# An attention kernel with separate instruction orders for even and odd steps, PV groups side by side, and score products placed by a table

## The edit

`KEY_ORDER` becomes another permutation. `PV_AT` becomes two tuples, one for each parity, in which more groups share a place and so follow each other with nothing between. Score unit `m` gets its place from a new tuple `SU_AT`, which is close to `m` but puts two units at some places and none at others. `AT` becomes two tables, and the places of the stages of the projection, gate and finish work move, as do those at the start (`BETWEEN`) and the order of the last ones (`LEFT_FINISH`). No instruction's shape and no buffer changes.

```diff
-KEY_ORDER = (1, 5, 6, 4, 0, 2, 7, 3)
+KEY_ORDER = (3, 6, 4, 5, 0, 2, 7, 1)
...
-PV_AT = (7, 11, 15, 19, 23, 27, 30, 31, 35, 38, 40, 40)
+PV_AT = ((9, 14, 17, 17, 22, 27, 30, 30, 36, 37, 40, 40), (7, 16, 18, 18, 25, 30, 30, 30, 35, 40, 40, 40))
+SU_AT = (1, 1, 2, 3, 4, 5, 6, 7, 8, 9, 10, 11, 12, 13, 13, 15, 16, 17, 18, 18, 20, 21, 22, 23, 24, 25, 26, 27, 28, 29, 30, 32, 32, 35, 35, 36, 37, 37, 38)
...
-PREPARE = {'norm': 1, 'fill xt': 4, 'read xt': 3, 'scan': 10, 'fill q': 12, 'read q': 13, 'mid q': 13, 'low q': 16, 'fill k': 16, 'read k': 18, 'mid k': 16, 'low k': 25, 'split': 13, 'scale': 26, 'fill v': 42, 'read v': 42, 'fill suf': 57, 'read suf': 58}
-FFN = {'halve': 20, 'near': 27, 'far': 28, 'fill ffn': 61, 'read ffn': 61, 'tanh': 62, 'gate': 63}
-FINISH = {'divide': 48, 'times': 55, 'fill ot': 64, 'read ot': 63, 'fill y': 66, 'read y': 66, 'add': 66, 'store': 65}
-AT = {'max 0': 2, 'fill out 0': 6, 'read out 0': 7, 'fill rows 0': 9, 'read rows 0': 8, 'v': 19, 'fill rows 1': 32, 'read rows 1': 31, 'fill out 1': 33, 'read out 1': 32, 'weight 0': 8, 'weight 1': 30, 'parts 0': 3, 'parts 1': 26, 'load 1': 0, 'load 0': 36}
+PREPARE = {'norm': 1, 'fill xt': 4, 'read xt': 4, 'scan': 12, 'fill q': 12, 'read q': 13, 'mid q': 18, 'low q': 20, 'fill k': 16, 'read k': 16, 'mid k': 21, 'low k': 26, 'split': 24, 'scale': 29, 'fill v': 42, 'read v': 42, 'fill suf': 51, 'read suf': 56}
+FFN = {'halve': 21, 'near': 27, 'far': 31, 'fill ffn': 59, 'read ffn': 59, 'tanh': 62, 'gate': 62}
+FINISH = {'divide': 35, 'times': 55, 'fill ot': 63, 'read ot': 63, 'fill y': 66, 'read y': 65, 'add': 68, 'store': 74}
+AT = ({'max 0': 2, 'fill out 0': 7, 'read out 0': 6, 'fill rows 0': 10, 'read rows 0': 10, 'v': 19, 'fill rows 1': 30, 'read rows 1': 31, 'fill out 1': 33, 'read out 1': 38, 'weight 0': 12, 'weight 1': 29, 'parts 0': 2, 'parts 1': 27, 'load 1': 4, 'load 0': 32}, {'max 0': 4, 'fill out 0': 6, 'read out 0': 6, 'fill rows 0': 10, 'read rows 0': 9, 'v': 18, 'fill rows 1': 31, 'read rows 1': 31, 'fill out 1': 34, 'read out 1': 34, 'weight 0': 4, 'weight 1': 29, 'parts 0': 1, 'parts 1': 27, 'load 1': 3, 'load 0': 31})
...
-                if PV_AT[m] == n + back * NAU:
+                if PV_AT[(parity + back) % 2][m] == n + back * NAU:
...
     for n in range(NAU):
         order.append((0, "AU", n))
-        order.append((1, "SU", n))
-        if n == HALF1 - 1:
-            order.append((1, "MAX", 1))
+        for m in range(NSU):
+            if SU_AT[m] == n:
+                order.append((1, "SU", m))
+                if m == HALF1 - 1:
+                    order.append((1, "MAX", 1))
         products(n)
```

More of the change, by code:

```diff
@@ L139 @@
 SBANKS, STBANKS = 3, 3
-PV_AT = (7, 11, 15, 19, 23, 27, 30, 31, 35, 38, 40, 40)
-assert all(at > units[-1] for at, units in zip(PV_AT, PV_UNITS))
+PV_AT = ((9, 14, 17, 17, 22, 27, 30, 30, 36, 37, 40, 40), (7, 16, 18, 18, 25, 30, 30, 30, 35, 40, 40, 40))
+SU_AT = (1, 1, 2, 3, 4, 5, 6, 7, 8, 9, 10, 11, 12, 13, 13, 15, 16, 17, 18, 18, 20, 21, 22, 23, 24, 25, 26, 27, 28, 29, 30, 32, 32, 35, 35, 36, 37, 37, 38)
+assert all(at > units[-1] for ats in PV_AT for at, units in zip(ats, PV_UNITS))
 DIAG_DONE = [n for n, u in enumerate(SU) if u[0]][1::2]
@@ L147 @@
 DIAG_AFTER = {min(n + DIAG_DELAY, (HALF1 if n < HALF1 else NSU) - 1): k for k, n in enumerate(DIAG_DONE)}
-LAST_FINISH = {35: ["divide", "times"], 36: ["fill ot"], 37: ["read ot"]}
-LEFT_FINISH = [("divide", 1), ("times", 1), ("fill y", 0), ("read y", 0), ("fill ot", 1), ("read ot", 1), ("add", 0), ("store", 0),
-               ("fill y", 1), ("read y", 1), ("add", 1), ("store", 1)]
-PREPARE = {'norm': 1, 'fill xt': 4, 'read xt': 3, 'scan': 10, 'fill q': 12, 'read q': 13, 'mid q': 13, 'low q': 16, 'fill k': 16, 'read k': 18, 'mid k': 16, 'low k': 25, 'split': 13, 'scale': 26, 'fill v': 42, 'read v': 42, 'fill suf': 57, 'read suf': 58}
@@ L159 @@
-FFN = {'halve': 20, 'near': 27, 'far': 28, 'fill ffn': 61, 'read ffn': 61, 'tanh': 62, 'gate': 63}
-FINISH = {'divide': 48, 'times': 55, 'fill ot': 64, 'read ot': 63, 'fill y': 66, 'read y': 66, 'add': 66, 'store': 65}
-AT = {'max 0': 2, 'fill out 0': 6, 'read out 0': 7, 'fill rows 0': 9, 'read rows 0': 8, 'v': 19, 'fill rows 1': 32, 'read rows 1': 31, 'fill out 1': 33, 'read out 1': 32, 'weight 0': 8, 'weight 1': 30, 'parts 0': 3, 'parts 1': 26, 'load 1': 0, 'load 0': 36}
+LAST_FINISH = {35: ['divide', 'times'], 36: ['fill ot'], 37: ['read ot']}
@@ new lines @@
+LEFT_FINISH = [('divide', 1), ('times', 1), ('read ot', 1), ('store', 0), ('read y', 0), ('fill y', 0), ('add', 0), ('fill ot', 1), ('read y', 1), ('add', 1), ('fill y', 1), ('store', 1)]
+PREPARE = {'norm': 1, 'fill xt': 4, 'read xt': 4, 'scan': 12, 'fill q': 12, 'read q': 13, 'mid q': 18, 'low q': 20, 'fill k': 16, 'read k': 16, 'mid k': 21, 'low k': 26, 'split': 24, 'scale': 29, 'fill v': 42, 'read v': 42, 'fill suf': 51, 'read suf': 56}
+FFN = {'halve': 21, 'near': 27, 'far': 31, 'fill ffn': 59, 'read ffn': 59, 'tanh': 62, 'gate': 62}
@@ L164, in step_order @@
 def step_order(parity):
-    order = []
+    order, at = [], AT[parity]
     def products(n):
@@ L182, in step_order @@
         order.append((0, "AU", n))
-        order.append((1, "SU", n))
-        if n == HALF1 - 1:
-            order.append((1, "MAX", 1))
+        for m in range(NSU):
[3 more added lines that the diff above has]
+                    order.append((1, "MAX", 1))
         products(n)
-        if n == AT["max 0"]:
+        if n == at["max 0"]:
             order.append((0, "MAX", 0))
         for half in range(2):
-            if n == AT[f"weight {half}"]:
+            if n == at[f"weight {half}"]:
                 order.append((half, "WEIGHT", half))
-            if n == AT[f"parts {half}"]:
+            if n == at[f"parts {half}"]:
                 order.append((half, "PARTS", half))
@@ L195, in step_order @@
             for kind in ("FILL", "READ"):
-                if n == AT[f"{kind.lower()} {what} {half}"]:
+                if n == at[f"{kind.lower()} {what} {half}"]:
                     order.append((step, kind, what, half))
@@ L200, in step_order @@
         order += [(0, "FINISH", stage) for stage, at in FINISH.items() if at == n + parity * NAU]
-        if n == AT["v"]:
+        if n == at["v"]:
             order.append((1, "LOADV"))
         for half in range(2):
-            if n == AT[f"load {half}"]:
+            if n == at[f"load {half}"]:
                 order.append((2, "LOAD", half))
@@ L266 @@
 FIRST += [("SETUP", "measure", 2), ("SETUP", "statistics", 2)]
[L267 to L270, removed]
+BETWEEN = {('scan', 0): 1, ('fill v', 0): 2, ('read v', 0): 0, ('scale', 0): -1, ('fill suf', 0): 7, ('read suf', 0): 7, ('fill v', 1): 9, ('read v', 1): 8, ('scan', 1): 9, ('scale', 1): 15, ('fill suf', 1): 12, ('read suf', 1): 13}
 MEASURE = {(0, 0, 16): 3, (0, 1, 8): 4, (0, 1, 20): 5, (0, 1, 32): 6}
```

## The computation

```python
x  = L0_attn_x                                   # (4, 1024, 128), float32
xn = layernorm(x)                                # eps 1e-5, no weights
# attention: 16 heads of 8; one (8, 24) weight shared by all heads
xh = xn.reshape(4, 1024, 16, 8).transpose(0, 2, 1, 3)
q, k, v = split(einsum('bhce,ef->bhcf', xh, Wqkv) + bqkv, 3)
att  = einsum('bhqe,bhke->bhqk', q, k) / sqrt(8)
mask = tril(ones((1024, 1024)), k=-1)            # masked scores become 0, and stay in the softmax
att  = softmax(att * mask)
s = einsum('bhqk,bhke->bhqe', att, v)            # -> (4, 1024, 128)
s = s @ Wr + br
# gate: x clipped and rounded to fp8 and back, a 128 x 128 product, silu
x_dq = fp8(clip(xn / input_scale, -448, 448)) * input_scale
g = silu(einsum('bsi,oi->bso', x_dq, weight_fp8 * weight_scale) + bias)
return x + s * g
```

## Where the time went without the edit

| what | before |
| --- | --- |
| time of the profiled execution, its span | 576.25 us, 574.4 us |
| PE, DVE, ACT, POOL busy | 523.2, 472.4, 453.2, 335.4 us |
| granted TensorE clock, mean of the span | 0.967 |
| in 66 us of the middle (278 to 344 us): PE, DVE, ACT, POOL busy | 64.56, 57.60, 57.81, 44.03 us |
| the same stretch: granted clock | 1.00 |
| PE waits from 80 to 540 us, the two largest that name another engine | 2.7 us for ACT top_t L664 (15 times), 2.4 us for ACT probs L679 (3 times) |
| chain that ended last | PE 74%, ACT 10%, issue 7%, DVE 6% |
| its costliest lines | pv_ps L835 21%, s_ps L802 19%, st_ps L816 19% |

### One profiled run, no edit

One profiled execution on the slowest core, in us unless ns is written; L12 is line 12 of the kernel. 1 busy time (PEld: TensorE's weight loads), 2 busy tenths in 40 slices (PEclk: granted clock), 3 DMA queues, 4 the chain that ended last, 5 costly groups with the idle time before them and its releaser, 6 DMA issues.

```text
span 574.4 us, 12829 instructions
## 1 busy us (share of the span) xinstructions
PE 523.2 (91%) x4012; PEld 245.4 (43%) x4066; DVE 472.4 (82%) x862; ACT 453.2 (79%) x950; POOL 335.4 (58%) x688
## 2 busy tenths in 40 slices
PE   2557899998999999999999999999999999999894
PEld 1242435443354435453455435543454434443332
DVE  5789898988987998979987998889887899789524
ACT  1342698888988898889888898889887888788882
POOL 4353387266853586467756686468657555564651
PEclk9866799998999999999999999999999999999998
DMA  5493134030520343030610243031601202010000
GB/s 183 124 278 93 43 129 122 3 85 2 178 73 2 85 142 109 3 100 11 209 36 21 83 166 86 1 102 44 195 15 44 62 13 75 1 63 1 3 19 38
DMA packets 41300, 43.70 MB, mean 76 GB/s; under 512 B 2064, under 2 KB 39440, under 8 KB 41232
## 3 DMA queue, kind: packets, MB, share of 16 engines
q1 hardware_dynamic: 40944, 42.34, 24.7%
q10 hardware_dynamic: 288, 0.53, 0.3%
HBM read 21.50 MB, written 20.97 MB: 74 GB/s over the span
## 4 chain that ended last, share of the span: by engine, by line
PE 74%; ACT 10%; issue 7%; DVE 6%; POOL 1%; DMA 1%; POOLq 0%; ACTq 0%; DVEq 0%
PE pv_ps L835 21%; PE s_ps L802 19%; PE st_ps L816 19%; PE mix_ps L730 5%; ACT probs L679 5%; PE mix_ps L781 3%; DVE tops L1026 2%; PE mix_ps L744 2%; ACT diag L650 2%; ACT top_t L664 1%; PE mix_ps L775 1%; POOL probs L1183 1%; PE st_ps L744 1%; ACT sums_t L686 1%; PE mix_ps L764 1%
## 5 line engine op out<-in xcount | busy, mean ns | idle before, releaser
L679 ACT ACTIVATE probs<-st_ps 128x512 f32<-128x512 f32 (+2 forms) x624 | 318.5, 571 | 63.0 <-PE st_ps L816 54.7
L1026 DVE TENSOR_REDUCE tops<-s_ps 128x1 f32<-128x512 f32 (+4 forms) x496 | 293.5, 631 | 46.7 <-PE s_ps L802 41.3
L802 PE MATMUL s_ps<-k_op,q_op 96*128 96x128 bf16 (+3 forms) x1152 | 232.5, 280 | 17.6 <-DMA k_op<-split_dram 5.3
L816 PE MATMUL st_ps<-q_op,k_op 128*128 128x512 bf16 (+3 forms) x714 | 206.7, 326 | 3.6 <-ACT probs L679 3.0
L1183 POOL TENSOR_SCALAR_AFFINE_SELECT probs<-probs 128x128 f32<-128x128 f32 (+2 forms) x368 | 128.9, 368 | 88.9 <-ACT probs L679 87.3
L835 PE MATMUL pv_ps<-probs,v_op 128*32 128x512 f32 (+3 forms) x1536 | 160.6, 498 | 0.8 <-POOL probs L1183 0.6
L816 PEld LDWEIGHTS st_ps<-q_op,k_op 128*128 128x128 bf16 x768 | 69.3, 98 | 150.7 <-ACT probs L679 110.7
L802 PEld LDWEIGHTS s_ps<-k_op,q_op 96*128 96x128 bf16 x1152 | 98.4, 99 | 69.0 <-DVE tops L1026 21.1
L650 ACT ACTIVATE diag<-s_ps 128x512 f32<-128x512 f32 x128 | 77.5, 606 | 11.2 <-PE s_ps L802 11.2
L1035 DVE TENSOR_REDUCE tops<-diag 128x8 f32<-128x1024 f32 x64 | 77.5, 1210 | 0.7 <-POOL diag L1141 0.5
L1141 POOL TENSOR_SCALAR_AFFINE_SELECT diag<-diag 128x1024 f32<-128x1024 f32 x64 | 69.9, 1093 | 13.0 <-ACT diag L650 12.5
(11 more groups left out here) (111 smaller groups left out, 420.7 us busy)
## 6 DMA issues: line engine op xcount, KB each, us to landing
split_dram<-qk_p SPq DMA_DIRECT2D x36, 384.0 KB, 3.4
q_op<-split_dram SPq DMA_DIRECT2D x32, 288.0 KB
k_op<-split_dram SPq DMA_DIRECT2D x32, 288.0 KB
out<-y SPq DMA_DIRECT2D x8, 256.0 KB, 2.0
split_dram<-qk_p SPq DMA_DIRECT2D x6, 288.0 KB, 4.4
split_dram<-probs SPq DMA_DIRECT2D x6, 288.0 KB, 3.9
x_all<-x SPq DMA_DIRECT2D x3, 512.0 KB, 6.7
split_dram<-qk_p SPq DMA_DIRECT2D x6, 96.0 KB, 2.1
```

Of the source, the lines that this page charges most:

```text
L679: act.activation(probs[:, buffer(n, t, RING, NAU), 0:w], st_ps[:, buffer(n, t, STBANKS, NAU), 0:w], ACT.Exp, scale=SCALE)\
L802: mm = pe.matmul(s_ps[:, buffer(n, t, SBANKS, NSU), c * w:(c + 1) * w], q_op[0:MROW, t % OPS, h, P * i:P * (i + 1)], k_op[0:MROW, t % OPS, ...
L816: mm = pe.matmul(st_ps[:, buffer(n, t, STBANKS, NAU), c * nq:(c + 1) * nq], k_op[:, t % OPS, h, P * kb:P * (kb + 1)], q_op[:, t % OPS, h, ...
L1026: dve.tensor_reduce(tops[:, half, i % 4, heads[0]:heads[-1] + 1, slot], s_ps[:, buffer(n, t, SBANKS, NSU), 0:len(heads) * nk * P].rearrang ...
```

## Timing with the edit

Faster: a run takes 0.81% less time than it did.

| | before | after |
| --- | --- | --- |
| median of 11 runs each | 574.68 us (573.87 to 576.8) | 570.00 us (567.77 to 573.34) |
| ratio after to before | | 0.9919 (95%: 0.9898 to 0.994) |
| profiled execution, its span | 576.25 us, 574.4 us | 573.34 us, 571.6 us |
| PE, DVE, ACT, POOL busy | 523.2, 472.4, 453.2, 335.4 us | 519.5, 467.2, 455.5, 334.3 us |
| mean granted clock | 0.967 | 0.966 |

The account below looks back on a forecast made before the run. PE was taken to bound the steady state. From 574.4 us, 11 us saved at junctions and 2.5 us given back in waits gave 566 us, with 558 to 574 in 8 of 10 cases.

Parts of the forecast that it names:

- TensorE as the bound: Steady state: PE busy 64.56 of 66 us, so only PE time that disappears is gained while ACT and DVE stay fed.
- The price of a junction and their number: PV groups side by side: 0.15 us for leaving plus 0.10 for entering, about 0.25 each; 48 more junctions, 44 counted, 11 us.
- The last step: Step without score products beside it, paced by ACT; its four junctions were left out, making 44 x 0.25 = 11 us.
- What the clumps give back: Three PV groups in a row keep PE from feeding ACT and DVE about 2 us; waits return 2 to 3 us.
- Next to nothing from the other moved stages: Moved stages other than the PV groups: next to nothing given back, since most ride in slack.
- The strongest way to a slower kernel: Clumped PV groups and doubled score units cost 1 us a step, 16 in all: 579 us; slower by over 0.5%: 0.13.

## Looking back

### Why the prediction was right in direction and half right in size

**The main cause.** The kernel became 4.7 us faster, and what pays for it is that six more PV groups in each pair of steps now follow another PV group with nothing between. Each such junction spares TensorE the way out of one group and the way into the next. With the six opened again by a single place, and all else as changed, the kernel took 582.6 us in place of 570.0: 12.6 us for 48 junctions, 0.26 us each, what the opening does to TensorE's waits included. The kernel before took 574.7 us, so the rest of the change is a loss of 7.9 us without the junctions. In the trace a 512- and a 384-column group take 1.65 us side by side and 1.79 us apart, and a group is entered 0.31 us after a 512-column score product, where another product follows after 0.21 to 0.22. TensorEngine Tiling (Array Packing), section Key Properties, of the Trainium skill says that a change of tiling mode (not of the tile within a mode) drains the engine. The trace fits this in where the extra time stands, though it doesn't show a drain: the PV products use 128x32 tiles, and apart from them only the row products, 12 columns wide, are entered after 0.31 us; float32 fills of full width are entered 0.22 us after a 512-column score product, without the extra 0.10.

**TensorE as the bound: right.** The prediction took it that only TensorE time that disappears is gained. The engine was busy for 64.56 of 66 us in the middle, and with the junctions opened a pair of steps in the middle took 1.42 to 1.45 us more, which is close to the price of six (1.47).

**The price of a junction and their number: right.** It was predicted as 0.25 us and 48 junctions, 44 of them on the path, 11 us. By the starts in the trace it is 0.24 to 0.25 us, and opened they cost 12.6 us. The last step was left out of the sum, since ScalarE paces it; it took 0.45 us more with its four junctions opened.

**What the clumps give back: mis-sized.** The prediction allowed 2 to 3 us for waits. In the steady part, from the end of step 0 to the end of step 15, the seven pairs of steps should have become 7 x 1.47 = 10.3 us shorter and the last step not; the part went from 468.18 to 465.79 us, so 7.9 us came back. In a late pair the waits themselves show it: 0.68 us before and 1.73 us after, 0.16 us hidden in each shown wait included. They are of two kinds. While TensorE runs two or three PV groups in a row, ScalarE and VectorE run dry. Then, in even steps, ScalarE is late with the copy that frees `mix_ps` (0.76 us of wait in place of 0.18), and in odd steps VectorE is late with the score banks (0.20 to 0.40 us at a time, where from 80 to 540 us it had never held TensorE). Steps 1 and 2 lost the most, 2.6 us: the square root of the statistics stands there, for which ScalarE loads tables twice, 1.28 us each, and TensorE waited for it 3.0 us in place of 1.8. The prediction said where such waits would come from, but gave their size from no row; it had 12% of average slack, and slack averaged over a step says little about a stretch of 2 us.

**"Next to nothing from the other moved stages": wrong.** This is the step that failed most. With the new PV places alone the kernel took 588.7 us, 14 us slower than before, though it has every junction. The pairs of steps carried 3.7 us more of waits, as in one place where the old suffix fill stood right behind two PV groups and ScalarE got no product for 2.30 us. With the places of the fills, reads and other stages moved as well, and nothing else, the kernel went from 591.4 to 573.0 us (both with the new PV and score places and the old order of the key blocks): 18.4 us. The order of the key blocks brought another 3.0, and all of the gain in the steady part: with the old order that part took 468.25 us, as long as before. The places of the score units cost 2.7 us where the fills were the old ones (588.7 to 591.4) and made no difference in the changed kernel (570.4 us without them). Nor are the new places good in themselves: with the PV groups back where they were, the kernel took 589.3 us. So either half of the change is a loss of 14 to 15 us, and only together do they gain. The strongest way to a slower kernel that the prediction named, waits of about 1 us a step, is what happens without the moved fills: 14 us over, with 11 to 12 us saved, are about 26 us more of waits in 16 steps. That 570.0 us came out near the 566 predicted is in part luck: the waits after the clumps stayed as small as they did only because the moved stages took 18 us away, and the prediction had neither the large cost nor the large remedy.

**What stays open.** The steady part explains 2.4 of the 4.7 us. The rest lies at the start and the end. In the two profiled executions the start was 2.1 us shorter and the end 1.7 us longer. The end differs by a store that took 3.8 us to land in this one execution and held the last addition for 1.7 us; with the score places undone the last but one store landed in time. If the execution of median time was spared that store, 2.4 and 2.1 us are nearly the 4.7 (an estimate). The start took 95.3 us before and between 89.7 and 93.4 us in the profiles of the changed kernel and the six variants, also with the PV groups set apart again (92.9) and with nothing new but the PV places and the order of the last stages (93.3), so the junctions aren't its main reason. With one profile each, no run tells what of this belongs to the change.

### What to carry to other kernels

Where column-tiled matmuls alternate with full-width ones on a saturated TensorE, each group left out of the alternation was worth about a quarter of a microsecond here; count junctions, not matmuls. Putting groups together makes stretches of 1.4 to 2.1 us in which the other engines get nothing, so the other large fills have to be moved away from them in the same change: judged one at a time, both moves looked like losses (588.7 and 589.3 us against 574.7). When sizing the waits, take the longest stretch without a product against what the banks hold, not the average slack, and add what the records hide: here each shown wait was 0.16 us longer than it looked.

### What the runs showed of the hardware

Of the products here, only those with narrow tiles are dear to enter. In the changed kernel a float32 fill of full width starts 0.22 us after a 512-column score product, where PV groups and the 12-column row products start after 0.31:

```profile
328.11 0.38 PE L801 MATMUL s_ps<-k_op,q_op 96*128 96x512 bf16 x1
328.33 1.02 PE L743 MATMUL mix_ps<-xn_t,w_early 128*128 128x512 f32 x2
```

The granted clock at the very end differed between executions of nearly the same program. In the changed kernel with the score units back at their places, the last matmuls (columns: us; busy and count of PE, PEld, DVE, ACT, POOL; granted clock, DMA share, GB/s), and below them the same eight matmuls there:

```profile
562.00:568.00 6.00, 1.88 (x8) 1.59 (x8) 2.08 (x3) 0.00 (x0) 0.00 (x0) 0.50 0.23 89
...
561.83 2.05 PE L729 MATMUL mix_ps<-w_late,o_t 128*128 128x128 f32 x8 [0.78 <-ACT o_t L690]
```

The clock is 0.50, the level of 1.2 GHz, and the eight take 2.05 us; at 1.00 they took 1.13 us in the kernel before. Ahead of the fall PE had waited several times in the last microseconds for ScalarE and VectorE, but it waits in the same places where the clock stayed at 1.00 until the matmuls were over, so these waits alone don't tell the two apart. The end of this execution, from the last copy of `pv_ps` on, was 13.0 us in place of 11.0. The same fall, and an end of 12.9 us, is in the profiles with the PV groups set apart again and with the key order of before; in the other five of the eight the clock held. So two times of such kernels that differ by 2 us may differ in this alone.

Stores that were never on the path took longer to land in the changed kernel. The line of the store in the changed kernel, then its queue (start us, us to issue):

```profile
DMA to landing us min/median/max: 2.0/4.5/5.3
...
312.25 0.32 SPq L538 DMA_DIRECT2D q_op<-split_dram  x1
312.62 0.41 SPq L538 DMA_DIRECT2D k_op<-split_dram  x1
313.17 0.36 SPq L551 DMA_DIRECT2D out<-y  x1
```

In the kernel before all eight landed within 2.0 to 2.1 us. There the store is issued at 313.10 us and the loads follow it at 314.91; now two loads of 288 KB stand less than 1 us ahead of it in the same queue. That is a likely reason for the ones in the loop, but not shown to be the only one: with the new PV places alone no load stands close ahead of the stores, and two of them still landed after 3.9 and 4.2 us. It doesn't explain the store at the end that took 3.8 us with no load near it.
